# Half of the last unit's lower parts on VectorE, and new order tables, in an attention kernel

### What does this kernel compute?

```python
def _L0_attn_ref(x, Wq, bq, Wk, bk, Wv, bv, proj):
    q = jnp.einsum('bse,hde->bhsd', x, Wq) + bq[None, :, None, :]
    k = jnp.einsum('bse,hde->bhsd', x, Wk) + bk[None, :, None, :]
    v = jnp.einsum('bse,hde->bhsd', x, Wv) + bv[None, :, None, :]
    causal = jnp.triu(jnp.ones((s, s), bool), 1)
    scores = jnp.einsum('bhsd,bhtd->bhst', q, k) / scale
    scores = jnp.where(causal[None, None], -jnp.inf, scores)
    att = jax.nn.softmax(scores, axis=-1) / scale
    z = jnp.einsum('bhst,bhtd->bhsd', att, v)
    z = z.reshape(b, s, h * dh)
    return z @ proj
...
xn = _layernorm(x, axis=-1)
s = _L0_attn_ref(xn, ...)
g = _silu(_L0_ffn_ref(xn, ...))
x = x + s * g
```

### What does the change do?

In unit 31 (`LAST`), DVE makes the lower part of every piece of odd number, under a semaphore of its own, `p_lo_tail`; POOL makes the even ones. `wait_lower` picks the semaphore for those who wait: ACT before it reuses a slot of `probs`, PE before the products. The step is entered nine times in DVE's list `ONCE`. All numbers of the tables `AT`, `V_AT` and `ONCE` are new as well; two of the tables are shown, with the nine entries.

```diff
 AT = {
     "pe": {
-        "score": (-0.92, 0.35, 1.44, 1.94, 2.41, 3.03, 4.06, 5.74, 7.31, 9.9, 10.95, 13.5, 13.97, 13.97, 15.37,
-            15.37, 15.51, 15.51),
...
+        "score": (-1, -0.75, 1.16, 2.04, 3.14, 4.44, 5.05, 6.61, 7.18, 9.53, 12.03, 12.91, 13.91, 13.91, 15.12,
...
     "pool": {
-        "score": (-2.27, -1.03, 0.22, 0.67, 0.9, 3.88, 3.88, 4.05, 4.22, 5.2, 5.42, 6.2, 6.31, 8.75, 11.19, 12.89,
-            13.17, 13.82),
-        "split": (0.79, 1.55, 2.31, 3.44, 3.54, 3.91, 4.2, 4.96, 5.6, 6.37, 7.11, 12.83, 12.83, 12.83, 13.16, 14.89,
-            16.23, 16.72),
-        "g_silu": (23.02,),
-        "out": (38.15,),
+        "score": (-1.97, -1.66, -1.36, 1.31, 1.31, 3.93, 3.98, 4.82, 5.03, 5.28, 6.12, 6.15, 6.83, 9.71, 9.97, 11.78,
+            14.22, 14.29),
+        "split": (3.51, 3.51, 3.51, 3.55, 4.22, 4.61, 4.86, 5.18, 5.81, 6.9, 7.32, 8.2, 8.36, 8.49, 13.32, 15.73,
+            16.34, 16.51),
+        "g_silu": (24.16,),
+        "out": (39.92,),
     },
...
+        (564.07, "split", 31, 1), (564.9, "split", 31, 3), (566.51, "split", 31, 5),
+        (568.13, "split", 31, 7), (568.85, "split", 31, 9), (571.75, "split", 31, 11),
+        (573.47, "split", 31, 13), (577.12, "split", 31, 15), (577.12, "split", 31, 17)],
...
@@ -360,6 +363,15 @@
                     "v_bound": v_bound_used}[kind]
             return name, u, (2 * n + 2 if kind == "maxT" else n + 1)
 
+        def wait_lower(eng, u, n):
+
+            if u < LAST or n < 0:
+                wait(eng, p_lo_ready, u, n + 1)
+            elif n % 2:
+                eng.wait_ge(s["p_lo_tail"], n // 2 + 1)
+            else:
+                wait(eng, p_lo_ready, u, n // 2 + 1)
+
         def in_tiles(ap):
 
             return ap.rearrange("p (t a two) -> p t a two", t=4, two=2)
@@ -382,7 +394,7 @@
         w_loaded = [ctx.enter_context(nc.semaphore(f"w_loaded{par}")) for par in range(2)]
         names = ("bv_loaded", "first_row", "first_maxT", "first_neg_max", "pj_loaded", "gw_loaded", "ident_zero", "ident_ready", "causal_ready", "causal_step", "ones_ready", "pow_ready", "var_eps_done",
                  "fixed_ready", "stats_done", "mv_done", "rstd_done", "xn_done",
-                 "kmax_ready", "kmax_row_ready", "wv_loaded", "v_max_ready", "v_scaled", "powers_ready", "gw_step", "gw_ready", "max_seen", "probs_seen",)
+                 "kmax_ready", "kmax_row_ready", "wv_loaded", "v_max_ready", "v_scaled", "powers_ready", "p_lo_tail", "gw_step", "gw_ready", "max_seen", "probs_seen",)
         s = {n: ctx.enter_context(nc.semaphore(n)) for n in names}
 
         block = ctx.enter_context(nc.Block())
@@ -498,7 +510,7 @@
 
             def item(kind, u, n):
                 par = u % 2
-                if kind == "split":
+                if kind == "split" and (u < LAST or n % 2 == 0):
 
                     cols = P * sum(w for _, _, w in PIECES[n % NPC])
                     wait(pool, p_hi_ready, u, n + 1)
@@ -557,7 +569,7 @@
                 if kind == "score":
                     wait(act, scores_ready, u, n + 1)
 
-                    wait(act, p_lo_ready, u, n + 1 - SLOTS)
+                    wait_lower(act, u, n - SLOTS)
                     cols = P * sum(w for _, _, w in PIECES[n % NPC])
                     inc(nc.scalar.activation(probs[:, (u * 2 * NPC + n) % SLOTS, 0:cols], score_ps[n % 2][:, 0:cols], ACT.Exp, scale=1.0 / SCALE), probs_ready)
                 elif kind == "split":
@@ -760,6 +772,12 @@
                 elif kind == "gk":
                     wait(dve, turn_ready[kind], u, n + 1)
                     gk_part(n, turn_bank(turn))
+                elif kind == "split":
+
+                    cols = P * sum(w for _, _, w in PIECES[n % NPC])
+                    wait(dve, p_hi_ready, u, n + 1)
+                    nc.vector.tensor_tensor(out=p_lo[:, (u * 2 * NPC + n) % PART_SLOTS, 0:cols], in0=probs[:, (u * 2 * NPC + n) % SLOTS, 0:cols],
+                                            in1=p_hi[:, (u * 2 * NPC + n) % PART_SLOTS, 0:cols], op=ALU.subtract).then_inc(s["p_lo_tail"], 1)
                 elif kind == "z":
                     store_z(u, n // 2, n % 2)
                 elif kind == "max":
@@ -913,7 +931,7 @@
                     for half in range(2):
                         if k == FIRST_OF[half]:
                             wait(pe, z_stored, u, h * 2 + half + 1 - 2)
-                    wait(pe, p_lo_ready, u, n + 1)
+                    wait_lower(pe, u, n)
                     fresh = {half for half in range(2) if k == FIRST_OF[half]}
                     head = u % QUAD * 2 + h
                     at = 0
```

More of the change, by code:

```diff
@@ L67 @@
     "pe": {
-        "score": (-0.92, 0.35, 1.44, 1.94, 2.41, 3.03, 4.06, 5.74, 7.31, 9.9, 10.95, 13.5, 13.97, 13.97, 15.37,
-            15.37, 15.51, 15.51),
[L70 to L78, removed]
+        "score": (-1, -0.75, 1.16, 2.04, 3.14, 4.44, 5.05, 6.61, 7.18, 9.53, 12.03, 12.91, 13.91, 13.91, 15.12,
+            15.39, 15.84, 16.21),
+        "pv": (4.6, 6.37, 6.98, 8.71, 9.19, 11.06, 13.16, 13.7, 15.21, 15.67, 15.86, 16.93, 18.01, 18.18, 19.99,
+            20.18, 21.54, 22.1),
+        "max": (-10.74, -10.38, -9.35, -8.9, -8.63, -6.66, -6.54, -5.12, -5.12, -4.47, -3.7, -3.43, -2.97, -2.62,
+            -1.8, -1.63, -0.96, -0.47, 1.03, 1.03, 2.12, 2.19, 2.66, 3.39),
@@ L79 @@
+        "maxT": (-2.42, 5.99),
+        "qk": (-20.36, -20.34, -17.03, -15.71),
+        "zT": (20.01, 26.25),
+        "proj": (32.71,),
+        "gate": (24.35,),
     },
     "act": {
[L81 to L85, removed]
@@ L86 @@
-        "zT_copy": (18.85, 26.23),
-        "g_tanh": (28.74,),
+        "score": (0.08, 0.52, 1.62, 2.87, 4.82, 7.08, 7.08, 8.35, 8.49, 11.47, 13.56, 13.56, 14.76, 14.77, 15.21,
+            15.58, 15.86, 16.89),
+        "split": (0.9, 2.64, 3.7, 6.38, 6.71, 7.93, 8.19, 9.08, 12.34, 14.24, 14.24, 14.76, 15.04, 15.48, 15.7,
+            16.94, 18.14, 18.4),
+        "qk": (-20.38, -20.38, -16.96, -13.25),
+        "zT_copy": (19.92, 26.55),
+        "g_tanh": (31.74,),
     },
     "dve": {
-        "max": (-10.6, -10.1, -9.96, -9.41, -9.36, -8.95, -8.44, -5.38, -4.78, -4.63, -4.57, -3.51, -3.08, -2.2,
-            -2.19, -0.05, 0.43, 0.58, 1.35, 1.46, 2.78, 3.24, 3.33, 3.54),
@@ L92 @@
[L92 to L96, removed]
+        "max": (-10.81, -10.52, -10.42, -8.7, -8.69, -8.47, -8.25, -7.73, -6.59, -5.9, -5.76, -5.68, -5.18, -4.26,
+            -1.34, -0.26, 0.08, 0.2, 1.1, 1.18, 3.08, 4.07, 4.24, 5.14),
+        "qk_lo": (-20.57, -19.73, -16.42, -12.79),
+        "z": (12.2, 15.34, 18.45, 23.24),
+        "neg_max": (-3.28, 6.26),
@@ L97 @@
+        "g_y": (25.04,),
+        "out": (30.96,),
     },
     "pool": {
-        "score": (-2.27, -1.03, 0.22, 0.67, 0.9, 3.88, 3.88, 4.05, 4.22, 5.2, 5.42, 6.2, 6.31, 8.75, 11.19, 12.89,
-            13.17, 13.82),
-        "split": (0.79, 1.55, 2.31, 3.44, 3.54, 3.91, 4.2, 4.96, 5.6, 6.37, 7.11, 12.83, 12.83, 12.83, 13.16, 14.89,
-            16.23, 16.72),
-        "g_silu": (23.02,),
-        "out": (38.15,),
+        "score": (-1.97, -1.66, -1.36, 1.31, 1.31, 3.93, 3.98, 4.82, 5.03, 5.28, 6.12, 6.15, 6.83, 9.71, 9.97, 11.78,
+            14.22, 14.29),
@@ L105 @@
+        "split": (3.51, 3.51, 3.51, 3.55, 4.22, 4.61, 4.86, 5.18, 5.81, 6.9, 7.32, 8.2, 8.36, 8.49, 13.32, 15.73,
+            16.34, 16.51),
+        "g_silu": (24.16,),
+        "out": (39.92,),
     },
     "sp": {
[L107 to L110, removed]
+        "qk": (-30.97, -27.82, -27.82, -23.93),
+        "neg_max": (-12.3, -1.12),
+        "out": (40.44,),
+        "lo": (-25.54, -25.41, -17.37, -17.37),
@@ L115 @@
     "pe": {
-        "v": (3.96, 4.79),
+        "v": (6.02, 6.32),
     },
     "act": {
-        "v1": (5.61, 6.88),
+        "v1": (7.38, 7.78),
     },
     "dve": {
-        "v2": (5.82, 7.75),
+        "v2": (7.12, 7.17),
     },
@@ L126 @@
 ONCE = {
[14 rows of a table removed]
-        (370.46, "xT", 0, 7), (-93.4, "w_scale", 0, 0), (-33.34, "w_scale", 1, 0), (-3.84, "w_scale", 2, 0),
-        (24.93, "w_scale", 3, 0), (31.42, "w_scale", 4, 0), (50.88, "w_scale", 5, 0),
-        (75.21, "w_scale", 6, 0), (93.56, "w_scale", 7, 0)],
[10 rows of a table removed]
[L154 to L160, removed]
@@ L161 @@
-    "sp": [(-39.76, "w", 0, 0), (1.25, "w", 1, 0), (3.17, "w", 2, 0), (26.4, "w", 3, 0), (37.63, "w", 4, 0),
-        (61.9, "w", 5, 0), (93.17, "w", 6, 0), (157.52, "w", 7, 0), (-13.32, "neg_max0", 0, 0)],
[14 rows of a table added]
+        (371.16, "xT", 0, 7), (-92.69, "w_scale", 0, 0), (-37.96, "w_scale", 1, 0), (-8.44, "w_scale", 2, 0),
+        (21.7, "w_scale", 3, 0), (34.29, "w_scale", 4, 0), (51.54, "w_scale", 5, 0),
+        (75.39, "w_scale", 6, 0), (100.39, "w_scale", 7, 0)],
[10 rows of a table added]
+        (-119.47, "w_max", 0, 0), (-61.32, "w_max", 1, 0), (-31.4, "w_max", 2, 0), (19.93, "w_max", 3, 0),
+        (26.63, "w_max", 4, 0), (35.37, "w_max", 5, 0), (56.41, "w_max", 6, 0), (83.51, "w_max", 7, 0),
```

(10 more changed lines are left out.)

### Where does the old version spend its time?

How to read it: one execution, slowest core, us unless ns; L and a number is a source line. 1 busy time by engine, 2 the same in 40 slices (tenths; PEclk the granted TensorE clock), 3 DMA queues, 4 the chain that set the end, 5 groups by cost and what they waited for, 6 DMA issues and landing times. The chain is left out here.

```text
span 930.9 us, 30679 instructions
## 1 busy us (share of the span) xinstructions
PE 873.6 (94%) x10914; PEld 640.0 (69%) x10914; DVE 802.1 (86%) x2585; ACT 802.3 (86%) x1587; POOL 830.8 (89%) x1077
## 2 busy tenths in 40 slices
PE   3799989999999998999999999899999999999986
PEld 2456666777777776777777776677777777777665
DVE  7799998999888986989988998788998889888862
ACT  2388988999989888999999997899999999998984
POOL 2078999999989999999999999999999999999995
PEclk9899999999999999999999999899999999999998
DMA  4333221333322223222223432123332223223300
GB/s 114 68 81 76 61 53 45 73 73 67 67 60 61 70 65 71 63 56 64 48 65 74 95 69 63 31 58 73 74 73 61 65 55 72 47 66 74 72 6 7
DMA packets 50936, 59.04 MB, mean 63 GB/s; under 512 B 13648, under 2 KB 26208, under 8 KB 50784
## 3 DMA queue, kind: packets, MB, share of 16 engines
q1 hardware_dynamic: 50784, 57.08, 27.3%
HBM read 4.36 MB, written 2.10 MB: 7 GB/s over the span
## 5 line engine op out<-in xcount | busy, mean ns | idle before, releaser
L505 POOL TENSOR_TENSOR p_lo<-probs,p_hi 128x512 f16<-128x512 f32 x576 | 658.8, 1160 | 10.8 <-ACT p_hi L572 6.2
L562 ACT ACTIVATE probs<-bank 128x512 f32<-128x512 f32 x576 | 338.6, 600 | 52.3 <-PE bank L905 36.4
L572 ACT ACTIVATE p_hi<-probs 128x512 f16<-128x512 f32 x576 | 356.7, 637 | 9.6 <-POOL probs L547 7.0
L927 PEld LDWEIGHTS bank<-V,p_hi 128*128 128x128 f16 x4608 | 254.0, 98 | 65.8 <-issue 8.1
L927 PE MATMUL bank<-V,p_hi 128*128 128x65 f16 (+1 forms) x4608 | 274.6, 194 | 4.3 <-POOL p_lo L505 2.5
L691 DVE CUSTOM_DVE_ANT_0 bank<-bank,causal 128x128 f32<-128x128 f32 (+3 forms) x512 | 251.2, 497 | 28.0 <-PE bank L950 20.0
L927 PE MATMUL bank<-V,p_lo 128*128 128x65 f16 x2304 | 259.7, 194 | 0.0
L904 PE MATMUL bank<-QA,KA 128*128 128x512 f16 (+3 forms) x832 | 241.4, 315 | 14.5 <-ACT probs L562 11.0
L905 PE MATMUL bank<-QB,KB 67*128 67x512 f16 (+3 forms) x832 | 253.1, 315 | 0.0
L950 PE MATMUL bank<-KA,QA 128*128 128x512 f16 (+3 forms) x768 | 227.8, 330 | 10.5 <-DMA QA<-QH 3.9
L927 PEld LDWEIGHTS bank<-V,p_lo 128*128 128x128 f16 x2304 | 213.0, 98 | 0.0
(11 more groups left out here) (120 smaller groups left out, 985.7 us busy)
## 6 DMA issues: line engine op xcount, KB each, us to landing
QA<-QH SPq DMA_DIRECT2D x128, 128.0 KB, 2.3
KA<-KH SPq DMA_DIRECT2D x64, 128.0 KB, 2.4
KB<-KH SPq DMA_DIRECT2D x64, 128.0 KB, 2.4
KA<-KL SPq DMA_DIRECT2D x64, 128.0 KB, 2.4
QB<-QL SPq DMA_DIRECT2D x64, 128.0 KB, 2.3
out_dram<-out_sb SPq DMA_DIRECT2D x32, 64.0 KB, 2.0
QB<-neg_max SPq DMA_DIRECT2D x126, 2.0 KB
x_sb<-in_L_attn_x_dram SPq DMA_DIRECT2D x3, 512.0 KB, 4.3
```

Of the source, the lines that this page charges most:

```text
L505: inc(pool.tensor_tensor(out=p_lo[:, (u * 2 * NPC + n) % PART_SLOTS, 0:cols], in0=probs[:, (u * 2 * NPC + n) % SLOTS, 0:cols], in1=p_hi[:, ...
L562: inc(nc.scalar.activation(probs[:, (u * 2 * NPC + n) % SLOTS, 0:cols], score_ps[n % 2][:, 0:cols], ACT.Exp, scale=1.0 / SCALE), probs_ready)
L572: inc(nc.scalar.activation(p_hi[:, (u * 2 * NPC + n) % PART_SLOTS, 0:cols], probs[:, (u * 2 * NPC + n) % SLOTS, 0:cols], ACT.Copy), p_hi_r ...
L927: last = mm(dst if v.shape[-1] == D + 1 else dst[:, 0:D], p, v, start=t // 4 in fresh, stop=x == len(products) - 1 and j == LAST_KEYS[t], ...
```

### What were the times without the change?

| | before |
|---|---|
| median of 3 runs | 935.09 us (931.32 to 939.35) |
| the profiled execution's own time | 932.67 us |
| its span | 930.9 us |
| busy PE, ACT | 873.6 us (94%), 802.3 us (86%) |
| busy DVE, POOL | 802.1 us (86%), 830.8 us (89%) |
| mean granted TensorE clock | 0.987 |

### Faster or slower?

The kernel now needs 0.88% more time.

The changed kernel takes 942.61 us (median of 11 runs, 937.93 to 946.65) against 933.94 us for the kernel before (median of 11, 931.23 to 939.35). The ratio is 1.0088, with a 95% interval of 1.0069 to 1.0107: slower, by 8.7 us. The profiled execution took 942.37 us, with a span of 940.4 us.

The account below looks back on a forecast made before the run. The prediction took TensorE as the limit mid-kernel and GpSimd in the last unit. From 935.1 us it took 3.5 for the last unit and zero for the tables, giving 931.6; it predicted 931.5 us, range 924 to 938.

Parts of the forecast that it names:

- 3.5 us gained in the last unit: Unit 31: nine of eighteen lower parts go from GpSimd to VectorE; the refilling chain through few buffers limits the gain to 3.5 us.
- nothing either way from the new order tables: All 32 units: reordered instructions counted as zero, with some 4 us of doubt either way, a little more towards gain.
- GpSimd would stop being the limit there: Last unit: GpSimd, busy 20.00 of 20 us, loses 10.4 us of lower parts; ScalarE is next.
- the 4.3 us between GpSimd's and ScalarE's busy times: Last unit, 900 to 920 us: at most 20.00 - 15.71 = 4.3 us can go, as ScalarE keeps exponentials and copies.
- The nine subtractions: Last unit, VectorE: nine lower parts at 0.67 us, 6.1 us in all, fit beside its 5.11 us in 20 us.
- The way named for the other side: Tables make TensorE wait 0.3 us more per unit: 9.6 us lost, about 941 us; slower by over 1% had chance 0.09.
- TensorE has nothing to give back where it is busy throughout: Middle of the kernel: TensorE, busy 100.00 of 100 us from 700 to 800, gains nothing from the new order.

### Why was the prediction wrong?

The prediction summed two terms, 3.5 us gained in the last unit and nothing either way from the new order tables, and came to 931.5 us with a range of 924 to 938. The kernel takes 942.6.

**The main cause is the order tables: they cost 12.1 us.** With the new tables and without the move the kernel took 945.44 us, against 933.34 for the kernel before beside it. The step that failed is "I count zero for it, as the likeliest value, with some 4 us of doubt to either side". It gave no reason for a zero, and only named places where the tables may win or lose some microseconds. But the positions only order each engine's list, and the kernel's pace hangs on how the lists fit together. In the changed kernel, putting back GpSimd's lists alone gave 962.01 us, the one-off steps (weights, first unit, normalisation) alone 963.50, and four positions of ScalarE's copies of Q and K alone 1034.03.

**The last unit went the forecast way, by less than forecast.** The prediction said that GpSimd would stop being the limit there, and it did: busy 20.00 of 20 us before, it came to 15.25 of 20. The move gained 1.1 us in the old tables (932.27 against 933.34 us, interval touching zero) and 2.8 us in the new ones (945.44 less 942.61), where the forecast had 3.5. The forecast took most of the 4.3 us between GpSimd's and ScalarE's busy times for the gain. With the move alone, in the old tables, GpSimd's load in that unit fell by 8.0 us and the unit only from 35.9 to 34.5: VectorE waited 6.6 us of it for ScalarE's copies, so the chain of exponential, copy, lower part and product through few buffers seems to set the pace. That is read from the trace and no run tests it. In the new tables the last unit is 38.0 us without the move and 34.2 with it, so what the move is worth depends on the tables around it. The nine subtractions took 0.881 us in the mean in the changed kernel, not 0.67.

**The way named for the other side had the right sum and the wrong form.** The prediction priced it at 0.3 us more in each of 32 units, 941 us in all. The loss is not spread. Five units in a row without one-off work, before and after:

```profile
633.80:764.80 131.00, 131.00 (x1696) 97.26 (x1696) 118.26 (x381) 122.23 (x241) 124.76 (x161) 1.00 0.29 64
```

```profile
645.40:775.50 130.10, 130.10 (x1697) 99.04 (x1697) 120.52 (x382) 121.68 (x241) 123.30 (x160) 1.00 0.29 65
```

(Columns: stretch, length, busy time and instructions of TensorE, its weight load, VectorE, ScalarE and GpSimd, granted clock, transfers.) The new order is 0.2 us a unit faster there, 26.0 us against 26.2; the traces with the new tables alone (26.1) and with the move alone in the old tables (26.2) show about the same. So "TensorE has nothing to give back where it is busy throughout" was also wrong: it is shown busy for 131.00 of 131.00 us, and the same work then took 130.10. The Trainium skill, Perfetto Trace Analysis, section "Identifying the Most-Contended Engine", says that matmul busy time is no good measure of how near TensorE is to its limit and that the busy share of the weight loads tells more; these two rows agree, with 74% and 76% of weight load.

**Where the 12 us are lost.** With the new tables and without the move, the kernel is 4.8 us late at the start of unit 3, loses 3.2 more in unit 3, 1.5 in unit 10 and 2.2 in the last unit. The changed kernel is 5.1 us late at the start of unit 3 (5.6 lost in unit 1 and 2.7 in unit 2, after 3.6 gained in unit 0), loses 3.0 in unit 3 and 1.9 in unit 10, and its last unit gives 1.8 back. Two things were tried on this.

- The first three units. With the old order in the first five units unit 3 began at 134.2 us, against 139.9 in the changed kernel and 134.8 before; it began at 139.6 with the new tables alone and at 134.6 with the move alone. So the new order of the first units costs about 5 us by itself. The kernel with the old order at the start took 955.24 us in all, because it lost about 20 us in units 3 to 7, where the two orders meet; its total is no evidence for either order. From unit 8 to the end it took 654.9 us, the changed kernel 657.8 and the kernel before 656.4: the new order hardly loses there, and gains little.
- GpSimd's unbroken 6.22 us of normalisation. TensorE waits for a lower part behind it, 2.79 us in unit 3 and 5.07 us in unit 10, and the granted clock falls to the half level during the wait (6.8 us of it each time). With the same work as eight steps among the others the kernel took 937.27 us: 5.3 us less, with unit 3 down from 34.4 to 29.7 us. This is a way to win back 5.3 us, not the cause of the difference. With 7/8 of the block's work left out the kernel before took 922.43 us and the changed one 932.69, 12.0 and 9.9 us less than their full forms, and still 10.3 us apart (8.3 in the means). In the kernel before TensorE waits behind the same block too, for probabilities: 8.8 us in three waits, against 11.3 in the changed kernel. The kernel before with its block in eight steps was not run.

Part of the distance may be the clock. The time times one minus the mean granted clock, the most that the slow level can have cost, is 13.1 us in the mean of 32 runs before, 17.0 us in the 11 runs after, and 10.2 us with the block in steps. If all of it was lost in each, 3.9 of the 8.7 us are the clock and the rest is waiting; how much each kernel really lost by it was not measured.

**What stays open.** Which pair of lists makes TensorE idle in the first three units was not isolated. Adding its gaps up to the start of unit 3, without the first wait of 14.3 us, gives 13.5 us before and 17.7 after; the added ones are short, at most 1.1 us each, for banks that VectorE frees and for Q. The late transfer of Q is the largest rival left: TensorE waits 11.0 us for it in all, 3.9 before. Seven of these waits, 6.6 us, lie between the start of unit 11 and the last unit of the changed kernel, and may use up what its faster middle gives:

```profile
PE bank L968 <- DMA QA<-QH: 6.6, 7, 1.8
```

It was tried only by putting ScalarE's copies of Q and K back, which took 1034.03 us by stopping ScalarE, and that can't tell. And the traces of the two kernels with 7/8 of the block's work left out end 2.0 us apart where the medians differ by 10.3, since a single execution can lie several microseconds from its median (from 937.93 to 946.65 us in the changed kernel): a single trace places a loss of 9 us only roughly.

### What carries over to other kernels?

Where several engines work through fixed lists, a new set of lists is one change and not many small ones: put a price on it with doubt of its own (here 12 us of 934, from numbers of a unit that mostly moved by less than two positions, and one-off steps that moved by up to 16), and don't expect a part of it to bring a part of the effect, since each part of the old tables put back here cost 13 to 91 us more. Judge it by the start of each unit in both traces rather than by the steady middle, which was faster here while the kernel lost. And a long block on an engine that feeds others can be worth cutting up (5.3 us for the same work in the changed kernel), before load is moved off that engine at the end.

### What did the runs show of the hardware?

The same subtraction takes longer on VectorE and on GpSimd when both do it at once. The changed kernel, VectorE and then GpSimd:

```profile
914.89 1.59 DVE L779 TENSOR_TENSOR p_lo<-probs,p_hi 128x512 f16<-128x512 f32 x1 [0.31 <-ACT p_hi L584]
...
923.41 0.68 DVE L779 TENSOR_TENSOR p_lo<-probs,p_hi 128x512 f16<-128x512 f32 x1
```

```profile
914.78 1.16 POOL L517 TENSOR_TENSOR p_lo<-probs,p_hi 128x512 f16<-128x512 f32 x1
...
923.51 1.59 POOL L517 TENSOR_TENSOR p_lo<-probs,p_hi 128x512 f16<-128x512 f32 x1 [0.78 <-ACT p_hi L584]
```

At 914.78 us GpSimd begins first and takes its usual 1.16 us, and VectorE, 0.11 us behind, takes 1.59 in place of 0.68. At 923.41 VectorE begins first and takes 0.68, and GpSimd, 0.10 us behind, takes 1.59 in place of 1.16. In both pairs the second one pays; if it stood still until the first was done, it would take 1.73 and 1.74 us. The Trainium skill, SBUF — State Buffer, section "SBUF: two separate sides", says that a VectorE operation with two inputs in SBUF and one of GpSimd that reads SBUF lock the same pair of ports, for a whole instruction; both pairs of rows agree to within 0.15 us. In this case work moved from GpSimd to VectorE thus cost more there (0.881 us in the mean of nine) than its duration alone says (0.67 at the least), since GpSimd went on with the same kind.

The granted clock of TensorE went from 2.4 to 1.2 GHz at 148.7 us in unit 3 of the changed kernel, and back at 155.5 (the granted clock, 0.50, is the number behind the five busy times):

```profile
148.70:155.50 6.80, 4.90 (x24) 3.61 (x24) 0.61 (x3) 3.45 (x7) 6.80 (x8) 0.50 0.03 8
```

Until then TensorE had waited 1.66 us (to 146.3 us), worked, and begun the wait of 2.79 us (147.7 to 150.5) in which the clock fell. A 128x512 matmul took 0.38 us at 147.4 us and 0.63 at 151.8. In unit 3 of the kernel before, two waits of 2.43 us (to 136.4 us) and 1.68 us (to 143.3) left the clock at 2.4 GHz, so the length of one wait alone does not tell these cases apart.
